# Issuing the logits of two steps of the first attention together, at the end of each odd step

### Which function is being tuned?

```python
L1 = jnp.einsum('bhnd,bhmd->bhnm', _l2norm(q1), _l2norm(k1)) * cos_scale
L2 = jnp.einsum('bhnd,bhmd->bhnm', _l2norm(q2), _l2norm(k2)) * cos_scale
...
G = jnp.tanh(delta_gain.reshape(1, H, 1, 1) * (L1 - L2))
A1 = jax.nn.softmax((L1 + G).astype(jnp.float32), axis=-1).astype(x.dtype)
A2 = jax.nn.softmax((L2 - G).astype(jnp.float32), axis=-1).astype(x.dtype)
...
attn = A1 - lambda_full * A2
y = jnp.einsum('bhnm,bhmd->bhnd', attn, v)
```

### What does the change do?

The call that issues the logits of step s + 2 in every round is taken out. At the end of each odd round, behind the background work, the logits of steps s + 2 and s + 3 are issued one after the other. Nothing changes on the other engines, nor in what the steps wait for.

```diff
             if 0 <= s + 3 < NSA:
                 step_d(s + 3)
-            if 0 <= s + 2 < NSA:
-                step_l(s + 2)
             if 0 <= s + 1 < NSA and on_pe(s + 1):
                 step_a(s + 1)
             for label in work.get(("a", s), ()):
                 background(label)
+            if on_pe(s):
+                for r in (s + 2, s + 3):
+                    if 0 <= r < NSA:
+                        step_l(r)
```

### Where does the old version spend its time?

How to read it: one execution, slowest core, us unless ns; L and a number is a source line. 1 busy time by engine, 2 the same in 40 slices (tenths; PEclk the granted TensorE clock), 3 DMA queues, 4 the chain that set the end, 5 groups by cost and what they waited for, 6 DMA issues and landing times.

```text
span 1649.7 us, 44230 instructions; the slowest of 8 cores (1634.8 to 1649.7 us)
## 1 busy us (share of the span) xinstructions
PE 1471.9 (89%) x13079; PEld 759.9 (46%) x13304; DVE 1077.7 (65%) x1971; ACT 1223.8 (74%) x1872; POOL 516.3 (31%) x993
## 2 busy tenths in 40 slices
PE   2899978889999899999998989986979999999998
PEld 1344424545555555555554555532433444444443
DVE  3474548878878788787887878844555644434345
ACT  1765729989999999999998999930145778888850
POOL 3010013444444444444444444453222322000001
PEclk9999989999999999999999999998999999999999
DMA  9714112310111201112011211175131242222224
GB/s 180 132 52 103 52 21 68 105 57 13 45 40 32 58 13 45 41 32 58 14 45 39 57 37 36 33 113 72 39 75 38 52 78 87 58 92 59 88 71 141
DMA packets 136600, 101.93 MB, mean 62 GB/s; under 512 B 102435, under 2 KB 122019, under 8 KB 136374
## 3 DMA queue, kind: packets, MB, share of 16 engines
q1 hardware_dynamic: 120054, 84.21, 19.2%
q0 software_dynamic: 16320, 14.88, 6.5%
HBM read 67.79 MB, written 17.83 MB: 52 GB/s over the span
## 4 chain that ended last, share of the span: by engine, by line
PE 62%; ACT 10%; issue 10%; DVE 9%; DMA 3%; SPq 3%; POOL 2%; another core or an unknown queue 1%; DVEq 0%; ACTq 0%; POOLq 0%
PE pY L810 9%; PE pqk L680 8%; PE pL L776 6%; PE pYb L936 5%; PE pS L912 5%; PE pD L797 4%; ACT E L1364 4%; PE pB L731 3%; PE pB L758 3%; ACT E L1359 2%; PE pS L872 2%; DVE Sx L1184 2%; PE pBc L872 2%; PE pBb L872 2%; ACT Gt L1351 2%
## 5 line engine op out<-in xcount | busy, mean ns | idle before, releaser
L1184 DVE TENSOR_TENSOR Sx<-pL,Gt 128x512 f32<-128x512 f32 x512 | 351.9, 687 | 147.0 <-PE pL L778 106.5
L1394 ACT ACTIVATE xn<-pS 128x1024 bf16<-128x1024 f32 (+1 forms) x320 | 276.5, 896 | 86.5 <-PE pS L914 68.9
L1351 ACT ACTIVATE Gt<-pD 128x512 bf16<-128x512 f32 x512 | 306.9, 599 | 40.0 <-PE pD L797 32.0
L810 PE MATMUL pY<-V,E 128*128 128x129 bf16 x4096 | 309.3, 222 | 24.8 <-ACT E L1364 12.4
L810 PEld LDWEIGHTS pY<-V,E 128*128 128x128 bf16 x4096 | 259.8, 98 | 96.1 <-issue 47.8
L1364 ACT ACTIVATE E<-Sx 128x1024 bf16<-128x1024 f32 x256 | 272.0, 1062 | 14.5 <-DVE Sx L1186 14.1
L797 PE MATMUL pD<-Qn,K 128*128 128x256 bf16 x1024 | 196.5, 273 | 24.9 <-ACT Gt L1351 17.1
L776 PE MATMUL pL<-Q,K 64*128 64x256 bf16 x1024 | 198.1, 273 | 21.6 <-ACT E L1359 10.6
L778 PE MATMUL pL<-Q,K 64*128 64x256 bf16 x1024 | 200.4, 276 | 0.0
L1186 DVE TENSOR_TENSOR Sx<-pL,Gt 128x512 f32<-128x512 f32 x256 | 174.1, 680 | 0.0
L1361 ACT ACTIVATE E<-Sx 128x512 bf16<-128x512 f32 x256 | 162.6, 635 | 0.7 <-DVE Sx L1184 0.7
(11 more groups left out here) (234 smaller groups left out, 2376.2 us busy)
## 6 DMA issues: line engine op xcount, KB each, us to landing
x<-xN SPq DMA_DIRECT2D x32, 512.0 KB, 5.6
x<-x SPq DMA_DIRECT2D x32, 512.0 KB, 3.2
out<-x SPq DMA_DIRECT2D x16, 512.0 KB, 2.9
x<-fker SPq DMA_DIRECT2D x3, 2048.0 KB
qp<-qb SPq DMA_DIRECT2D x160, 32.0 KB, 1.8
x<-WoT SPq DMA_DIRECT2D x2, 2048.0 KB
w_q<-WqT POOLq DMA_DIRECT2D x2, 1024.0 KB, 25.8
w_k<-WkT POOLq DMA_DIRECT2D x2, 1024.0 KB, 42.1
```

The source lines that it names most:

```text
L810: m = pe.matmul(pY[sg][:, VA * b:VA * (b + 1)], E[s % E_RING][:, sg, jj, 128 * b:128 * (b + 1)], V[:, 2 * k + jj, VA * h:VA * (h + 1)], st ...
L1184: m = ve.tensor_tensor(sx[:, 0, :], pL[2 * (s % 2)][:, :], gt[:, :], OP.add)
L1351: ac.activation(Gt[r % G_RING][:, :], pD[:, :], AF.Tanh).then_inc(s_g, 1)
L1394: ac.activation(EB[s % EB_RING][:, :, q0:QT], pS[s % 2][:, :, q0:QT], AF.Exp, scale=0.125, bias=EXPB_SHIFT).then_inc(b_e, 1)
```

### What were the times without the change?

| what | before |
|---|---|
| median of 3 runs | 1647.7 us (1647.51 to 1651.47) |
| profiled execution, its own time | 1651.21 us |
| span of its slowest core | 1649.7 us |
| spans of all cores | 1634.8 to 1649.7 us |
| 700 to 800 us, TensorE busy | 92.59 us, granted clock 1.00 |
| 700 to 800 us, ScalarE busy | 95.02 us |
| 700 to 800 us, VectorE busy | 81.55 us |

### Did it help?

The edit cost 1.6% of the run time.

The changed kernel takes 1674.48 us (median of 4 runs, 1672.53 to 1676.42) against 1647.61 us (median of 4 runs of the kernel before): a ratio of 1.0159, 95% interval 1.0136 to 1.0181, or 26.9 us slower. The profiled execution took 1672.53 us, with a span of 1671.0 us on the slowest core, 21.3 us over the 1649.7 us of the trace before. From the start of the first exponential of an even step to the start of the last, the first attention takes 853.5 us in the trace (246.59 to 1100.04) and took 830.7 (246.76 to 1077.41). The rest of the span is 817.5 us after and 819.0 before, so all of the loss between these two traces lies in that stage.

The account below looks back on a forecast made before the run. TensorE and ScalarE were taken to share the limit in the stage where the change acts. 52 x 0.646 - 19 gave 14 us saved: 1633 us expected, between 1608 and 1664.

Parts of the forecast that it names:

- 33 us saved: In the stage where the change acts: 52 us less TensorE work, 64.6% of the chain on TensorE, worth some 33 us.
- 19 lost: At each of 64 units' ends: TensorE waits an estimated 0.3 us for VectorE's late sum, giving back 19 us.
- ScalarE's waits cap the gain at about 46 us: Whole stage: ScalarE waits 32.0 us on pD and 14.1 on VectorE's sums, all a quicker TensorE could give back.
- a visit to the 64-row logits costs 0.2 us: TensorE, each pair of steps: entering and leaving the 64-row matmuls costs about 0.10 + 0.105 us.
- 52 us of TensorE's time is saved: TensorE, 256 pairs of steps: one entry and one exit fewer in each saves 52 us.
- The strongest way to the other side: Each unit's end: pD late by 0.43 + 0.32 us, 48 us outweighing 33, near 1662; slower by over 0.3%: chance 0.33.

### Why was the prediction wrong?

The main cause: at the end of each unit of eight steps the logits of step 4, which wait for VectorE's late sum of step 2, went ahead of two steps of values in TensorE's queue, and the work behind them was held: pD of step 5 (the product that ScalarE's tanh reads) by 0.65 us and that tanh by 0.60 us. With that one move taken back the kernel ran at the time of the kernel before (ratio 1.0002); with that move alone in the kernel before it was 1.46% slower, against 1.59% for the whole change. In the forecast's own terms, 33 us saved less 19 lost became about nothing saved and some 27 us lost.

- **That ScalarE's waits cap the gain at about 46 us: sound, but only a cap.** Its 32.0 us wait for pD grew to 80.8.
- **That a visit to the 64-row logits costs 0.2 us and 52 us of TensorE's time is saved: the first half holds.** Where TensorE runs without a gap, two sets of logits together take 0.54 us, where they took 0.64, and the change back to 128 rows, about 0.1 us, is paid once in two steps instead of twice. The 52 us in all were not measured.
- **That 64.6% of it, 33 us, would reach the time, since TensorE's lines make up that share of the chain of waits: this is the step that failed.** Nothing of it reached the time. With three of a unit's four pairs put together and the logits of step 4 left in their old place, the kernel took the time of the kernel before (ratio 1.0002). Next to the kernel in which only the odd steps' logits were moved, behind the background work, these three pairs made a unit 0.19 us longer (12.81 to 13.00 us), 12 us over 64 units. TensorE's waits grew instead: for ScalarE's tanh before the next pD from 13.9 us without pairs to 36.3 with three, for VectorE's sum before the logits from 1.2 to 9.7. And pD came late in the even rounds of TensorE's loop, where the early logits now stood in front of it: counted from the exponential of step 1, pD of step 6 begins at 3.81 us in both kernels, that of step 7 at 5.52 instead of 5.29. ScalarE's wait for pD rose from 16.3 to 36.2 us. A share of the chain says who ended last in that stretch; it is no rate at which a saving comes out. Pairs put together at another place, behind pD, were not tried, so what the saved changes of tile shape are worth by themselves stays open.
- **That TensorE would stand about 0.3 us for each unit's end, with the values and pD behind it, 19 us in all: the right mechanism, and too small.** Next to the kernel with the logits of step 4 in their old place, TensorE stood 0.43 us, the logits themselves put 0.33 us more ahead of the values, and pD of step 5 came 0.77 us later (2.97 us after the exponential of step 1 begins, instead of 2.20). The unit became 0.43 us longer, 27.5 us over 64 units.
- **The strongest way to the other side, a pD held at each unit's end by the wait and by the logits' length, 48 us against 33 saved, near 1662 us: this is what happened.** The hold was sized rightly, 0.75 us forecast and 0.77 measured at pD, but only 0.43 us of it stayed in the unit's length, so the 48 were too many; the 33 that were set against them were not there. That 1662 lies near the measured time is partly luck, since these two errors oppose each other.
- **Not seen: the move of the odd logits behind the background work is a gain by itself,** 0.69% (ratio 0.9931). TensorE's wait for a bank that an exponential still reads fell from 10.6 to 3.1 us, which fits with background work filling that time, though no run tested it alone. By the units' lengths the change is made of 12.81 - 13.05 = -0.24 us for this move, +0.19 for three pairs and +0.43 for the fourth, +0.38 in all, 24 us over 64 units.

Moving pD of step 5 ahead of the held values in the changed kernel took its tanh's wait from 45.9 to 1.6 us, and still left the kernel 0.96% slower than before: a 29.4 us wait for TensorE's subtraction of Gt for step 3, also behind the values, took its place. And with the logits of step 4 behind the values but still ahead of pD, the tanh waited 23.0 us and the kernel was 0.15% slower. So a sum of waits is not a sum of time lost either.

### What carries over to other kernels?

Before putting work together on an engine that issues in order, ask of each piece what it waits for and what stands behind it: a piece that is moved ahead of ready work lends its wait to all of it. Look for the round in which its producer is late, here the one in which VectorE also copies the unit's result, and leave that round out; here that brought back the old time and no more. Test the parts of a move one at a time: here a gain of 0.69% lay hidden in a change that lost 1.59%.

### What was not expected of the hardware?

Nothing of the hardware as such. The change of tile shape cost what the rows before the change showed, about 0.1 us on entering and on leaving the 64-row matmuls, and the granted clock was 1.00, the 2.4 GHz level, from 700 to 800 us before and after.
